# First layer norm's tiles turned to features by transposing transfers on SyncE's queue, in place of TensorE's transposes and the copies out of PSUM

## The chip, the cores and the metric

The kernel runs on the 8 cores of one Trainium2 chip. Each core has its own engines: PE (TensorE, matmuls), DVE (VectorE), ACT (ScalarE), POOL (GpSimd) and SP (SyncE, which here only issues transfers), and 16 DMA engines. The metric is the device time in microseconds (us) of the slowest core. The cores share nothing but the input weights; each computes 1024 tokens.

## What is computed

One layer of a sequence model with a layer norm behind each half, cut to what matters here:

```
x1 = layernorm(x + L0_attn(x))          # L0_attn: rms norm, five projections, a scan, gate, Wout + bias + x
x2 = layernorm(x1 + L0_ffn(x1))         # L0_ffn: h = silu(x1 Wg) * (x1 Wu); y = h Wd
```

Here D = 2048 features, 8192 hidden units in L0_ffn, no learned scale in the layer norm. A core has x1 first as tokens by features (`xln_tm`: 128 tokens on the partitions, 2048 features in a row, bf16), since the norm runs over a token's features; the matmuls of L0_ffn contract over features and need it as features by tokens (`xl`).

## The kernel before

The program is written by hand per engine, in the order in which each engine runs it, with semaphores between the engines.

**The stages.** The projections and the scan take the time up to about 834 us. Then comes the output projection: 8 tiles of 128 tokens (`tt` = 0 to 7), each in four groups (`dc`) of 16 matmuls of 128x512, into six banks of `psA` in turn (`out_part`, L612). DVE adds each group to `ut` (L1199), which holds twice the input plus the bias (L1089), takes its statistics (L1201), and after the fourth group of a tile computes mean and deviation (L1095 to L1106, the root on ACT in L816) and writes the normalised tile to `xln_tm` (L1208), which raises `s_ln`. Then come the first two pairs of hidden blocks, `FIRST`: 8 groups of 16 matmuls (L642), four that read the first 512 tokens (`xl` buffers B11 and B21, called xl_71 and xl_72 in listings), then four that read the last 512 (B12 and B22, xl_75 and xl_74). The rest of L0_ffn's first half (L506, 62 steps of a seven-product scheme whose operands are sums of `xl` buffers, made by DVE in L1128) and its second half (L707) follow.

**Turning a tile.** In `ln_tr(tt)` PE transposes the 16 blocks of 128x128 of a tile into `psB` (L595), eight per bank; DVE copies the lower eight into `xl` (`lower`, L1112) and ACT the upper eight (`upper`, L821). PE does this for tile tt-1 behind the four groups of tile tt, for tile 6 behind the last group of the projection, and for tile 7 behind the second group of `FIRST`. `tiles_in` makes the first and the fifth group of `FIRST` wait for the copies.

**SP's queue.** SP issues, in this order: the bias `bc` (L350), the input tiles `ut` (L354, 1 MB each, two buffers; that of tile tt+2 waits for `s_ln` of tile tt), the stores of the normalised tiles 4 to 7 to `tokens` (L357, 0.5 MB each), and then the stores of hidden values (L360). Transfers of weights are POOL's: the four of `FIRST` (L426) once `s_ln` is 1, the next (L435) once the fifth group of `FIRST` is done.

Of the kernel before, what the change touches and what calls it, by code (L numbers as in the profile page):

```python
# [7 lines left out]
BF16 = mybir.dt.bfloat16  # L8
U8 = mybir.dt.uint8
AF = mybir.ActivationFunctionType  # L10
# [4 lines left out]
NTT = NT // 128  # L15
# [159 lines left out]
def build_program():  # L175
# [5 lines left out]
    d_x = dram("x_own", [NT, D], F32)  # L181
# [14 lines left out]
    d_ln = nc.dram_tensor("tokens1", [4, 128, D], BF16, kind="Internal").ap()  # L196
# [18 lines left out]
    B11, B21, S3, B22, B12, S1, S2 = range(7)  # L215
# [10 lines left out]
    xln_tm = at("xln_tm", [128, NTT, D], BF16, 64)  # L226
    xl = [at(f"xl{i}", [128, 8, 512], BF16, kb) for i, kb in enumerate((96, 104, 132, 168, 160, 180, 188))]
# [33 lines left out]
    sem = nc.alloc_semaphore  # L261
# [14 lines left out]
    s_mm = sem("s_mm")  # L276
    s_ss = sem("s_ss")
    s_rd = sem("s_rd")
    s_tr = sem("s_tr")
    s_sq = sem("s_sq")  # L280
    s_cp = sem("s_cp")
    s_ao = sem("s_ao")
    s_th = sem("s_th")
    s_nm = sem("s_nm")
    s_tl = sem("s_tl")
    s_vo = sem("s_vo")
    s_rt = sem("s_rt")
    s_rb = sem("s_rb")
# [46 lines left out]
    with nc.Block() as block:  # L335

        @block.sync
        def _(sy):
            for n in range(4):
                st = xs[1] if n == 1 else xs[0]  # L340
                for c in range(8):
                    if n >= 2:
                        sy.wait_ge(s_xn, (n - 2) * 32 + 2 * c + 2 if n == 2 else 32 + 2 * c + 2)
                    sy.dma_start(out=st[:, 2 * c:2 * c + 2, :],
                                 in_=d_xf[n // 2][n % 2, :, 2 * c:2 * c + 2, :]).then_inc(s_xs[n % 2][c], 16)
                if n == 0:
                    for dst, src in ((rmv, d_rms), (fbv, d_fb), (gscv, d_gsc), (uscv, d_usc), (idb, d_idb)):
                        sy.dma_start(out=dst[:], in_=src).then_inc(s_c, 16)
            sy.wait_ge(s_gt, 4 * KP)
            sy.dma_start(out=bc[:], in_=d_ob.broadcast_to([128, D])).then_inc(s_bc, 16)  # L350
            for tt in range(NTT):
                if tt >= 2:
                    sy.wait_ge(s_ln, tt - 1)
                sy.dma_start(out=ut[tt % 2][:], in_=d_x[tt * 128:(tt + 1) * 128, :]).then_inc(s_u[tt % 2], 16)  # L354
            for tt in range(4, NTT):
                sy.wait_ge(s_ln, tt + 1)
                sy.dma_start(out=d_ln[tt - 4], in_=xln_tm[:, tt, :]).then_inc(s_xl, 16)  # L357
            for ic in range(KI):
                sy.wait_ge(s_vo, vo_h1(ic))
                sy.dma_start(out=d_hh[ic], in_=hs[ic % 4][:]).then_inc(s_sp[ic % 4], 16)  # L360
            sy.wait_ge(s_vo, VO_DN)
            sy.dma_start(out=bc[:], in_=d_dsc.broadcast_to([128, D])).then_inc(s_bc, 16)
            sy.wait_ge(s_mm, MM_DN)
            sy.wait_ge(s_xl, 64)
            for j in range(4):
                sy.wait_ge(s_sp[j], KI * 4)
            for c in range(8):
                sy.dma_start(out=hh[1][:, 8 * c:8 * c + 8, :],
                             in_=d_hh[8 * c:8 * c + 8].rearrange("k p n -> p k n")).then_inc(s_hr, 16)
            for j in range(4):  # L370
                sy.wait_ge(s_dx, dn(0, 3, j) + 1)
                sy.dma_start(out=xln_tm[:, j, :], in_=d_ln[j]).then_inc(s_xr[j], 16)
            for tt in range(NTT):
                for hb in range(2):
                    sy.wait_ge(s_nm, 2 * tt + hb + 1)
                    sl = slice(hb * 1024, (hb + 1) * 1024)
                    sy.dma_start(out=d_out[tt * 128:(tt + 1) * 128, sl], in_=yb[:, tt % 4, sl]).then_inc(s_st, 16)
            sy.wait_ge(s_st, 32 * NTT)
# [75 lines left out]
        def _(t):  # L454
# [130 lines left out]
                elif bank(g) == 4:  # L585
                    t.wait_ge(s_cs, cs(NQ - 1, "G"))

            def transposes(n, src):

                for hb in range(2):  # L590
                    if n >= 1:
                        t.wait_ge(s_th if hb else s_tl, n)
                    for j in range(8):
                        dc = hb * 8 + j
                        ins = t.transpose(psB[:, hb, :].bitcast(BF16)[:, j * 128:(j + 1) * 128],  # L595
                                          src[:, dc * 128:(dc + 1) * 128], idb[:])
                    ins.then_inc(s_tr, 1)

            def ln_tr(tt):
                t.wait_ge(s_ln, tt + 1)  # L600
                transposes(tt, xln_tm[:, tt, :])

            def tiles_in(n):
                t.wait_ge(s_tl, n)
                t.wait_ge(s_th, n)

            def out_part(tt, dc, k0, k1):
                g = g_out(tt, dc)
                if k0 == 0:
# [16 lines left out]
            for tt in range(1, NTT):  # L626
                for dc in range(4):
                    out_part(tt, dc, 0, KS)
                ln_tr(tt - 1)

            tiles_in(4)
            for d, (b, s, h) in enumerate(FIRST):
                w = 2 * b + s
                if d == 2:
                    ln_tr(NTT - 1)
                if d == 4:
                    tiles_in(NTT)
                t.wait_ge(s_of, w + 1)
                group_free(G_FIRST + d)
                for k in range(16):  # L640
                    x = xl[(B11, B12)[h] if k < 8 else (B21, B22)[h]]
                    ins = t.matmul(psA[:, bank(G_FIRST + d), :], wb[fslot(w)][:, k, :], x[:, k % 8, :],  # L642
                                   start=(k == 0), stop=(k == 15))
                ins.then_inc(s_mm, 1)
# [88 lines left out]
        def _(a):  # L733
# [81 lines left out]
                a.wait_ge(s_vs, vs(n, 2))  # L815
                a.activation(lst[:, i, 1:2], lst[:, i, 0:1], AF.Sqrt).then_inc(s_rt, 1)  # L816

            def upper(n):

                a.wait_ge(s_tr, 2 * n + 2)  # L820
                a.activation(xl[(B21, B22)[n // 4]][:, :, n % 4 * 128:(n % 4 + 1) * 128],  # L821
                             psB[:, 1, :].bitcast(BF16).rearrange("p (a c) -> p a c", a=8), AF.Copy).then_inc(s_th, 1)

            def normalise(tc, j):

                n = NTT + tc * 4 + j
# [3 lines left out]
                    a.activation(yb[:, j, sl], yb[:, j, sl], AF.Identity, bias=lst[:, j, 3:4], scale=lst[:, j, 2:3]).then_inc(s_nm, 1)  # L830

            for tt in range(NTT):
                if tt >= 1:
                    upper(tt - 1)
                ln_root(tt, tt % 4)

            def first(d):
                b, s, h = FIRST[d]
                a.wait_ge(s_mm, MM_OUT + G_FIRST + d + 1)
                a.activation(fg[b][:, HALF[h]], psA[:, BANK[(G_FIRST + d) % NB], :], AF.Silu,  # L840
                             scale=gscv[:, b:b + 1]).then_inc(s_ao, 1)
# [26 lines left out]
                    a.wait_ge(*eaten(r - 2, "C22" if name == "M3" else "C11"))  # L868
                a.activation(u[:], psA[:, bank, :], AF.Copy).then_inc(s_cp, 1)  # L869

            first(0)
            upper(NTT - 1)
            for d in (2, 4, 6):
                first(d)
            a.wait_ge(s_r2, NTT)
            for r in range(NFQ):
# [16 lines left out]
        def _(v):  # L893
# [193 lines left out]
            def residual(tt):  # L1087
                v.wait_ge(s_u[tt % 2], 16 * (tt // 2 + 1))
                v.scalar_tensor_tensor(ut[tt % 2][:], ut[tt % 2][:], 2.0, bc[:], ALU.mult, ALU.add).then_inc(s_r2, 1)  # L1089
# [16 lines left out]
                v.tensor_mul(lst[:, i, 2:3], lst[:, i, 2:3], lst[:, i, 3:4]).then_inc(s_vs, 1)  # L1106
                v.wait_ge(s_vs, b + 6)

            def lower(n):

                v.wait_ge(s_tr, 2 * n + 1)
                v.tensor_copy(xl[(B11, B12)[n // 4]][:, :, n % 4 * 128:(n % 4 + 1) * 128],  # L1112
                              psB[:, 0, :].bitcast(BF16).rearrange("p (a c) -> p a c", a=8)).then_inc(s_tl, 1)

            def take_off(w):

                v.wait_ge(s_w[fslot(w)], fcount(w))
# [73 lines left out]
            for tt in range(NTT):  # L1191
                u = ut[tt % 2]
                i = tt % 4
                v.wait_ge(s_r2, tt + 1)
                for dc in range(4):
                    g = g_out(tt, dc)
                    sl = slice(dc * 512, (dc + 1) * 512)
                    v.wait_ge(s_mm, MM_OUT + g + 1)
                    v.tensor_add(u[:, sl], psA[:, BANK[g % NB], :], u[:, sl]).then_inc(s_vo, 1)  # L1199
                    v.wait_ge(s_vo, VO_END + g + 1)  # L1200
                    v.bn_stats(bst[:, i, dc, :], u[:, sl]).then_inc(s_bn, 1)  # L1201
                if tt >= 1:
                    lower(tt - 1)
                if tt in (5, 6):
                    take_off(2 * (tt - 5))
                    take_off(2 * (tt - 5) + 1)
                ln_chain(tt, i, 4 * (tt + 1))
                v.tensor_scalar(xln_tm[:, tt, :], u[:], agg[:, i, 0:1], lst[:, i, 2:3],  # L1208
                                ALU.subtract, ALU.mult).then_inc(s_ln, 1)
                if tt + 1 < NTT:  # L1210
                    residual(tt + 1)
# [5 lines left out]
                                       ALU.mult, ALU.mult).then_inc(s_vs, 1)  # L1217


            for i in range(4):  # L1220
                lsum(S3, B21, ALU.subtract, B11, i)
            lower(NTT - 1)
            first(1)
            v.wait_ge(s_tl, NTT)
            v.wait_ge(s_th, NTT)
            for i in range(4):
                lsum(S2, B12, ALU.subtract, B22, i)
            first(3)
# [160 lines left out]
```

## Time and profile before

| | us |
|---|---|
| median of 3 runs | 2188.38 (2187.87 to 2188.53) |
| the profiled execution's own time | 2188.79 |
| its span, slowest core (core 7) | 2187.3 |
| spans of all cores | 2184.2 to 2187.3 |
| PE busy in the span | 2135.9 |

The granted clock of PE is 0.994 to 0.998 on every core. The profile page lists busy times per engine, the chain of work that ended last (followed back from the last instruction to what released each step), groups of instructions by line, and transfers. Times in the trace are from the span's start.

### The profile page before, as it was taken

To read this page: it belongs to the slowest core of one execution; us is meant where nothing else is said; L and a number is where in the kernel's file an instruction comes from. 1 tells how busy PE (TensorE), PEld (TensorE's weight loads), DVE (VectorE), ACT (ScalarE), POOL (GpSimd) and SP (SyncE) were. 2 spreads that over 40 slices of the span, in tenths; PEclk is the share of its full clock that TensorE was granted. 3 is DMA by queue.
4 is the path that set the end of the run, shared out by engine and by line. 5 is a ranking of instruction groups with operands and counts; after the bars stand their busy time and mean duration, and the time that the engine had idled before them with its cause. 6 is when DMAs were issued, how large, how long until landed. Compare 5 with 4: busy or idle time off the path is not lost.

```text
span 2187.3 us, 30511 instructions; the slowest of 8 cores (2184.2 to 2187.3 us)
## 1 busy us (share of the span) xinstructions
PE 2135.9 (98%) x10184; PEld 975.9 (45%) x10184; DVE 1355.3 (62%) x2091; ACT 429.2 (20%) x634; POOL 227.1 (10%) x406
## 2 busy tenths in 40 slices
PE   4999999999999999999999999999999999999997
PEld 2444444444444444444444444444444444444443
DVE  4578787667666665876767676767676433333333
ACT  3323222222222220012222222222222100001001
POOL 0000000101010100000000000100000112111110
PEclk9999999999999999999999999999999999999999
DMA  9777656687778765223323232323232574466444
GB/s 250 112 114 130 91 79 93 83 113 101 110 101 115 103 90 141 75 98 107 106 89 107 90 109 87 109 88 109 87 109 89 183 264 148 154 202 222 152 151 150
DMA packets 85509, 268.44 MB, mean 123 GB/s; under 512 B 9328, under 2 KB 25712, under 8 KB 84080
## 3 DMA queue, kind: packets, MB, share of 16 engines
q0 software_dynamic: 57600, 209.74, 43.6%
q1 hardware_dynamic: 27760, 56.75, 8.3%
q8 instruction: 89, 1.46, 0.3%
q14 instruction: 60, 0.49, 0.1%
HBM read 255.97 MB, written 18.87 MB: 126 GB/s over the span
## 4 chain that ended last, share of the span: by engine, by line
PE 92%; DVE 4%; DMA 2%; issue 1%; ACT 0%; SPq 0%; DVEq 0%; ACTq 0%; POOLq 0%
PE psA L506 66%; PE psA L707 19%; PE psA L612 4%; PE psA L490 2%; PE psA L642 1%; DMA xs<-x_pre_fm 1%; DVE xq L912 1%; DMA ut<-x_own 1%; DVE hj L937 1%; DMA wb<-wdn 0%; PE psB L595 0%; DMA bc<-down_sc 0%; DVE xq L918 0%; PE psB L474 0%; DVE tB L997 0%
## 5 line engine op out<-in xcount | busy, mean ns | idle before, releaser
L506 PE MATMUL psA<-xl,fc 128*128 128x512 bf16 x2480 | 555.3, 379 | 0.0
L506 PE MATMUL psA<-xq,wc 128*128 128x512 bf16 x2440 | 547.2, 379 | 4.4 <-ACT tB L788 2.2
L506 PEld LDWEIGHTS psA<-xl,fc 128*128 128x128 bf16 x2480 | 242.7, 98 | 292.6
L506 PEld LDWEIGHTS psA<-xq,wc 128*128 128x128 bf16 x2440 | 238.4, 98 | 293.4 <-issue 6.7
L707 PE MATMUL psA<-wb,hh 128*128 128x512 bf16 x1648 | 360.9, 379 | 1.8 <-DVE yb L1298 1.2
L707 PEld LDWEIGHTS psA<-wb,hh 128*128 128x128 bf16 x1648 | 161.0, 98 | 197.0 <-issue 3.2
L506 PE MATMUL psA<-xl,wb 128*128 128x512 bf16 x992 | 234.2, 379 | 0.0
L506 PE MATMUL psA<-xq,wb 128*128 128x512 bf16 x976 | 230.4, 379 | 0.0
L1124 DVE TENSOR_SCALAR wb<-wb 128x2048 bf16<-128x2048 bf16 x103 | 71.3, 700 | 222.2 <-DMA wb<-wdn 214.5
L506 PEld LDWEIGHTS psA<-xl,wb 128*128 128x128 bf16 x992 | 97.1, 98 | 117.0
L435 POOL DMA_DIRECT2D wb<-wgu x124 | 66.7, 542 | 765.4 <-PE psA L506 350.6
L506 PEld LDWEIGHTS psA<-xq,wb 128*128 128x128 bf16 x976 | 95.2, 98 | 113.8
L1183 DVE TENSOR_TENSOR uB<-uA,psA 128x512 f32<-128x512 f32 x62 | 42.7, 688 | 132.5 <-PE psA L506 132.5
L1153 DVE TENSOR_TENSOR fc<-wb,wb 128x1024 bf16<-128x1024 bf16 x186 | 121.9, 684 | 0.0
L931 DVE TENSOR_TENSOR wc<-wb,wb 128x1024 bf16<-128x1024 bf16 x183 | 119.8, 683 | 0.0
L612 PE MATMUL psA<-wo_a,hg 128*128 128x512 bf16 x448 | 101.4, 379 | 0.0
L451 POOL DMA_DIRECT2D wb<-wdn x103 | 66.1, 642 | 315.3 <-PE psA L707 288.1
L997 DVE TENSOR_TENSOR tB<-tA,psA 128x512 f32<-128x512 f32 x61 | 41.9, 687 | 88.9 <-PE psA L506 88.8
L707 PE MATMUL psA<-wd,hh 128*128 128x512 bf16 x400 | 90.9, 379 | 1.9 <-DVE wb L1124 1.9
L931 DVE TENSOR_TENSOR wc<-wb 128x1024 bf16<-128x1024 bf16 x122 | 80.2, 684 | 16.5 <-DMA wb<-wf 12.4
L1153 DVE TENSOR_TENSOR fc<-wb 128x1024 bf16<-128x1024 bf16 x124 | 82.6, 688 | 10.6 <-DVE wb L1118 10.4
L869 ACT ACTIVATE uA<-psA 128x512 f32<-128x512 f32 x62 | 37.0, 597 | 252.5 <-PE psA L506 252.5
(97 smaller groups left out, 1603.2 us busy)
## 6 DMA issues: line engine op xcount, KB each, us to landing
wb<-wgu POOLq DMA_DIRECT2D x128, 512.0 KB, 4.2
wb<-wdn POOLq DMA_DIRECT2D x103, 512.0 KB, 3.6
wb<-wf POOLq DMA_DIRECT2D x32, 512.0 KB, 9.2
wb<-wzg POOLq DMA_DIRECT2D x32, 512.0 KB, 8.4
wb<-wz POOLq DMA_DIRECT2D x32, 512.0 KB, 8.3
wd<-wdn POOLq DMA_DIRECT2D x25, 512.0 KB, 3.7
xs<-x_pre_fm SPq DMA_DIRECT2D x16, 512.0 KB, 14.9
xs<-x_own_fm SPq DMA_DIRECT2D x16, 512.0 KB, 13.2
```

What stands on the lines that cost most here:

```text
L435: g.dma_start(out=wb[fslot(w)][:], in_=d_gu[2 + r // 2 * 2 + b, r % 2]).then_inc(s_w[fslot(w)], 16)
L451: g.dma_start(out=dst, in_=d_dn[dg, b].rearrange("p a c -> p (a c)")).then_inc(s_wd[n % NDN], 16)
L490: ins = t.matmul(psA[:, g % NB, :], wb[w % 4][:, k, :], x[:, k % 8, :], start=(k == 0), stop=(k == 15))
L506: ins = t.matmul(psA[:, bank, :], w(k), x[:, k, :], start=(first and k == 0), stop=(k == 7), skip_group_check=True)
L612: ins = t.matmul(psA[:, bank(g), :], hg[:, k, tt * 128:(tt + 1) * 128], wo_k(k)[:, dc * 512:(dc + 1) * 512], start=(k == 0), stop=(k == KS ...
L707: ins = t.matmul(psA[:, bk, :], hh[tc][:, 4 * b + k, j * 128:(j + 1) * 128], wd[n % NDN][:, k * 512:(k + 1) * 512], start=(b == 0 and k == ...
L869: a.activation(u[:], psA[:, bank, :], AF.Copy).then_inc(s_cp, 1)
L931: v.tensor_tensor(wc[q % 2][i][:], l, r, op).then_inc(s_cb, 1)
L997: v.tensor_sub(tB[q % 2][:], tA[q % 2][:], psA[:, q % 2, :]).then_inc(s_cs, 1)
L1124: v.tensor_scalar(wd[n % NDN], wd[n % NDN], -128.0, None, ALU.add).then_inc(s_of, 1)
L1153: v.tensor_tensor(fc[r % 2][i][:], l, rr, op).then_inc(s_cb, 1)
L1183: v.tensor_sub(uB[r % 2][:], uA[r % 2][:], psA[:, r % 2, :]).then_inc(s_cs, 1)
```

## The change

The transposes on PE, both copies out of `psB` and their semaphores are gone. SP issues for each normalised tile two transfers that transpose (256 KB each, one per half of the features), from `xln_tm` straight into the `xl` buffers; they count on `s_xt[0]` for tiles 0 to 3 and on `s_xt[1]` for tiles 4 to 7. The first and the fifth group of `FIRST` on PE wait for all eight transfers of their half, and so does DVE ahead of the two blocks of sums that read them. In SP's program the loads of `ut`, the transposing transfers and the stores to `tokens` are now in one loop over the tiles.

```diff
+            residual(0)
+            residual(1)
             for tt in range(NTT):
-                if tt >= 2:
-                    sy.wait_ge(s_ln, tt - 1)
-                sy.dma_start(out=ut[tt % 2][:], in_=d_x[...]).then_inc(s_u[tt % 2], 16)
-            for tt in range(4, NTT):
                 sy.wait_ge(s_ln, tt + 1)
-                sy.dma_start(out=d_ln[tt - 4], in_=xln_tm[:, tt, :]).then_inc(s_xl, 16)
+                if tt + 2 < NTT:
+                    residual(tt + 2)
+                for hb in range(2):
+                    dst = xl[((B11, B21), (B12, B22))[tt // 4][hb]]
+                    sy.dma_start(out=dst[:, :, tt % 4 * 128:(tt % 4 + 1) * 128], in_=xln_tm[:, tt, hb * 1024:(hb + 1) * 1024],
+                                 transpose=True).then_inc(s_xt[tt // 4], 16)
+                if tt >= 4:
+                    sy.dma_start(out=d_ln[tt - 4], in_=xln_tm[:, tt, :]).then_inc(s_xl, 16)
...
             for tt in range(1, NTT):
                 for dc in range(4):
                     out_part(tt, dc, 0, KS)
-                ln_tr(tt - 1)
-
-            tiles_in(4)
+
+            t.wait_ge(s_xt[0], 16 * 8)
             for d, (b, s, h) in enumerate(FIRST):
                 w = 2 * b + s
-                if d == 2:
-                    ln_tr(NTT - 1)
                 if d == 4:
-                    tiles_in(NTT)
+                    t.wait_ge(s_xt[1], 16 * 8)
...
+            v.wait_ge(s_xt[0], 16 * 8)
             for i in range(4):
                 lsum(S3, B21, ALU.subtract, B11, i)
-            lower(NTT - 1)
             first(1)
-            v.wait_ge(s_tl, NTT)
-            v.wait_ge(s_th, NTT)
+            v.wait_ge(s_xt[1], 16 * 8)
             for i in range(4):
                 lsum(S2, B12, ALU.subtract, B22, i)
```

How SP's queue stands around the tiles, before. `ut_125` and `ut_126` are the two input buffers, `tokens` the stores:

```order
10 L354 DMA ut_125<-x_own 128x2048
11 L354 DMA ut_126<-x_own 128x2048
12 L354 DMA ut_125<-x_own 128x2048 [waits s_ln]
13 L354 DMA ut_126<-x_own 128x2048 [waits s_ln]
17 L354 DMA ut_126<-x_own 128x2048 [waits s_ln]
18 L357 DMA tokens<-xln_tm 128x2048 [waits s_ln] x4
```

and SP's queue now, for the first tiles and for tiles 5 and 6:

```order
10 L350 DMA ut_125<-x_own 128x2048
11 L350 DMA ut_126<-x_own 128x2048
12 L350 DMA ut_125<-x_own 128x2048 [waits s_ln]
13 L360 DMA_TRANSPOSE xl_71<-xln_tm 128x8x128
14 L360 DMA_TRANSPOSE xl_72<-xln_tm 128x8x128
15 L350 DMA ut_126<-x_own 128x2048 [waits s_ln]
28 L350 DMA ut_126<-x_own 128x2048 [waits s_ln]
29 L360 DMA_TRANSPOSE xl_75<-xln_tm 128x8x128
30 L360 DMA_TRANSPOSE xl_74<-xln_tm 128x8x128
31 L363 DMA tokens<-xln_tm 128x2048
32 L360 DMA_TRANSPOSE xl_75<-xln_tm 128x8x128 [waits s_ln]
```

Each load of `ut` from the fourth on now stands behind the two transposing transfers of an earlier tile, and each transposing pair from tile 5 on behind a store.

PE's program from the last group of the projection into `FIRST`, before:

```order
550 L612 MATMUL psA<-wo_a,hg 128x512 x14
551 L612 MATMUL psA<-wo_b,hg 128x512 x2
552 L595 MATMUL psB<-idb,xln_tm 128x128 x16
553 L642 MATMUL psA<-xl_71,wb_100 128x512 x8
554 L642 MATMUL psA<-xl_72,wb_100 128x512 x8
555 L642 MATMUL psA<-xl_71,wb_101 128x512 x8
556 L642 MATMUL psA<-xl_72,wb_101 128x512 x8
557 L595 MATMUL psB<-idb,xln_tm 128x128 x16
558 L642 MATMUL psA<-xl_71,wb_102 128x512 x8
```

and now:

```order
544 L599 MATMUL psA<-wo_a,hg 128x512 x14
545 L599 MATMUL psA<-wo_b,hg 128x512 x2
546 L626 MATMUL psA<-xl_71,wb_100 128x512 x8
547 L626 MATMUL psA<-xl_72,wb_100 128x512 x8
548 L626 MATMUL psA<-xl_71,wb_101 128x512 x8
549 L626 MATMUL psA<-xl_72,wb_101 128x512 x8
550 L626 MATMUL psA<-xl_71,wb_102 128x512 x8
```

All eight runs of 16 transposes are gone from PE's program; what is left stands in the order of before.

## Rows read from the trace of the kernel before

**Rows 1.** The page: busy time of each engine, and the chain by engine.

```profile
PE 2135.9 (98%) x10184; PEld 975.9 (45%) x10184; DVE 1355.3 (62%) x2091; ACT 429.2 (20%) x634; POOL 227.1 (10%) x406
PE 92%; DVE 4%; DMA 2%; issue 1%; ACT 0%; SPq 0%; DVEq 0%; ACTq 0%; POOLq 0%
```

**Rows 2.** The chain in order of time: start us, us, what.

```profile
834.73 11.47 DMA ut<-x_own
...
860.75 13.81 PE psA L612 x64
874.57 0.89 PE psB L595 x16
...
948.10 0.89 PE psB L595 x16
948.99 6.91 PE psA L642 x32
955.90 0.89 PE psB L595 x16
956.79 20.72 PE psA L642 x96
977.51 747.66 PE psA L506 x3464
```

**Rows 3.** Timeline of PE at the first transposes: start, us, instruction, [idle before].

```profile
858.65 0.59 PE L612 MATMUL psA<-wo_b,hg 128*128 128x512 bf16 x2
...
859.70 1.05 PE L595 MATMUL psB<-idb,xln_tm 128*128 128x128 bf16 x16 [0.45 <-DVE xln_tm L1208]
```

**Rows 4.** Timeline of DVE: tiles 0 and 1, and tile 7.

```profile
858.21 1.34 DVE L1208 TENSOR_SCALAR xln_tm<-ut,agg,lst 128x2048 bf16<-128x2048 f32 x1
...
861.92 0.69 DVE L1199 TENSOR_TENSOR ut<-psA,ut 128x512 f32<-128x512 f32 x1 [0.17 <-DVE ut L1089]
...
948.21 0.69 DVE L1199 TENSOR_TENSOR ut<-psA,ut 128x512 f32<-128x512 f32 x1 [1.50 <-PE psA L612]
...
949.61 0.67 DVE L1112 COPY xl<-psB 128x1024 bf16<-128x1024 bf16 x1
...
952.23 1.35 DVE L1208 TENSOR_SCALAR xln_tm<-ut,agg,lst 128x2048 bf16<-128x2048 f32 x1
```

**Rows 5.** Groups of instructions by line, 820 to 985 us: busy, mean ns, idle before.

```profile
L821 ACT ACTIVATE xl<-psB 128x1024 bf16<-128x1024 bf16 x8 | 8.2, 1024 | 70.6 <-PE psB L595 70.6
...
L1112 DVE COPY xl<-psB 128x1024 bf16<-128x1024 bf16 x8 | 5.4, 676 | 0.5 <-PE psB L595 0.5
```

**Rows 6.** DMA issues: count, KB each, median us from issue to landing.

```profile
ut<-x_own SPq DMA_DIRECT2D x8, 1024.0 KB, 6.6
...
bc<-out_bias SPq DMA_DIRECT2D x1, 1024.0 KB, 7.8
...
gscv<-gate_sc SPq DMA_DIRECT2D x1, 32.0 KB, 12.4
uscv<-up_sc SPq DMA_DIRECT2D x1, 32.0 KB, 12.1
idb<-ident_bf SPq DMA_DIRECT2D x1, 32.0 KB, 12.6
```

**Rows 7.** Timeline of SP's queue: start of issue, its us.

```profile
7.06 0.64 SPq L348 DMA_DIRECT2D gscv<-gate_sc  x1
7.74 0.73 SPq L348 DMA_DIRECT2D uscv<-up_sc  x1
8.51 0.81 SPq L348 DMA_DIRECT2D idb<-ident_bf  x1
...
834.35 0.33 SPq L350 DMA_DIRECT2D bc<-out_bias  x1
```

**Rows 8.** The four stores to `tokens` (L357).

```profile
DMA to landing us min/median/max: 2.6/6.1/10.2
```

**Rows 9.** Busy time per engine in a stretch, then PE's clock, DMA share, GB/s.

```profile
860.00:875.00 15.00, 15.00 (x89) 7.46 (x87) 13.21 (x20) 1.23 (x2) 2.11 (x4) 1.00 0.70 234
```

More of the change, by code:

```diff
@@ L278, in build_program @@
     s_rd = sem("s_rd")
-    s_tr = sem("s_tr")
+    s_xt = [sem(f"s_xt{j}") for j in range(2)]
     s_sq = sem("s_sq")
@@ L282, in build_program @@
     s_ao = sem("s_ao")
-    s_th = sem("s_th")
     s_nm = sem("s_nm")
-    s_tl = sem("s_tl")
     s_vo = sem("s_vo")
@@ L350, in _, with residual @@
             sy.dma_start(out=bc[:], in_=d_ob.broadcast_to([128, D])).then_inc(s_bc, 16)
+            def residual(tt):
+                sy.dma_start(out=ut[tt % 2][:], in_=d_x[tt * 128:(tt + 1) * 128, :]).then_inc(s_u[tt % 2], 16)
+            residual(0)
+            residual(1)
             for tt in range(NTT):
-                if tt >= 2:
-                    sy.wait_ge(s_ln, tt - 1)
-                sy.dma_start(out=ut[tt % 2][:], in_=d_x[tt * 128:(tt + 1) * 128, :]).then_inc(s_u[tt % 2], 16)
-            for tt in range(4, NTT):
                 sy.wait_ge(s_ln, tt + 1)
-                sy.dma_start(out=d_ln[tt - 4], in_=xln_tm[:, tt, :]).then_inc(s_xl, 16)
+                if tt + 2 < NTT:
[6 more added lines that the diff above has]
+                    sy.dma_start(out=d_ln[tt - 4], in_=xln_tm[:, tt, :]).then_inc(s_xl, 16)
             for ic in range(KI):
@@ L586, in group_free @@
                     t.wait_ge(s_cs, cs(NQ - 1, "G"))
[L588 to L605, printed above, removed]
             def out_part(tt, dc, k0, k1):
@@ L816, in ln_root @@
                 a.activation(lst[:, i, 1:2], lst[:, i, 0:1], AF.Sqrt).then_inc(s_rt, 1)
[L818 to L822, printed above, removed]
             def normalise(tc, j):
@@ L832, in _ @@
             for tt in range(NTT):
-                if tt >= 1:
-                    upper(tt - 1)
                 ln_root(tt, tt % 4)
@@ L869, in f_copies @@
                 a.activation(u[:], psA[:, bank, :], AF.Copy).then_inc(s_cp, 1)
-            first(0)
-            upper(NTT - 1)
-            for d in (2, 4, 6):
+            for d in (0, 2, 4, 6):
                 first(d)
@@ L1107, in ln_chain @@
                 v.wait_ge(s_vs, b + 6)
[L1109 to L1113, printed above, removed]
             def take_off(w):
@@ L1201, in _ @@
                     v.bn_stats(bst[:, i, dc, :], u[:, sl]).then_inc(s_bn, 1)
-                if tt >= 1:
-                    lower(tt - 1)
                 if tt in (5, 6):
```

## The prediction

> **What bounds the kernel now.** I read the page's busy times and its chain of waits first. PE is busy for 98% of the span and stands for 92% of the chain [rows 1], so whatever leaves PE's program leaves the time, unless another engine or a transfer becomes late. Then I read the chain in order of time at the place of the change [rows 2]. Behind each block of 64 projection matmuls (13.81 us) stands a run of 16 transposes of 0.89 us, and the same again ahead of `FIRST` and inside it; from 860.75 us to the end of `FIRST` at 977.51 the chain has no wait at all and nothing but PE in it. So here a microsecond of PE is a microsecond of the kernel, and behind it lie 747.66 us of PE without a wait, so that a gain made here is carried on.
>
> **What is removed.** Eight runs of transposes. Seven cost 0.89 us each on the chain (three of them are in [rows 2], the other four repeat them), 6.23 us. The first costs more, since PE waits for the first normalised tile: the last projection matmul ahead of it ends at 858.65 + 0.59 = 859.24 [rows 3], the next block starts at 860.75 [rows 2], so 1.51 us, of which 0.45 is the wait for `xln_tm` [rows 3]. That wait goes too, because nothing on PE needs tile 0 before `FIRST` any more. Sum: 6.23 + 1.51 = **7.74 us off PE's chain**. The copies of DVE (8 of 0.676 us, 5.4 us) and ACT (8 of 1.024 us, 8.2 us) [rows 5] lie beside PE's work; I count them at nothing. They matter only in that DVE finishes a tile some 0.6 us earlier.
>
> **Is DVE late next?** PE's tile shrinks from 14.70 to 13.81 us. Ahead of tile 7's last addition DVE idled 1.50 us waiting for PE [rows 4]; it loses 0.89 of that and wins the 0.67 of its copy back, so it still idles 1.3 us. At the start it is nearest: DVE's first addition to tile 1 ends at 861.92 + 0.69 = 862.61 [rows 4], and the bank that it frees is wanted by the third group of tile 2, which starts half a block after 859.24, at 866.1. So 3.5 us are left. No new wait on DVE.
>
> **What is added.** SP issues 16 transposing transfers. Nobody waits for them one by one; two things depend on them:
> (a) PE ahead of the fifth group of `FIRST`, DVE ahead of its second block of sums, for tile 7's pair. PE ends the projection at 948.10 - 5.96 (the six runs ahead of it that are gone) = 942.1. DVE normalised tile 7 at 952.23 + 1.35 = 953.58 [rows 4], 5.5 us behind PE's last matmul at 948.10; without the copy of 0.67 it is 4.9, so at 947.0. PE needs the pair at 942.1 + half of the 27.63 us that `FIRST`'s matmuls take (6.91 + 20.72 [rows 2]), at 955.9. The pair has some **8.9 us** from the norm's end to landing. Queued behind the waiting DVE instruction are the second evacuation of `FIRST` and further sums, which PE needs only for the seven-product steps at 942.1 + 27.6; if the pair lands by 955.9, DVE's rows from there on take no more than before.
> (b) The loads of `ut`, which stand on the same queue behind the pair of an earlier tile, and tile 7's pair, which stands behind everything else. From the norm of tile 0 (858.21 + 1.34 = 859.6 [rows 4]) to 955.9 there are 96.3 us. In them the queue must carry six loads of `ut`, eight pairs and three stores. What one more load takes of the queue: `bc` landed at 834.35 + 7.8 = 842.15 [rows 6, 7], the load of `ut` behind it at 834.73 + 11.47 = 846.20 [rows 2], so 4.05 us per 1 MB. For a store I take the shortest landing, 2.6 us [rows 8]. 96.3 - 6 x 4.05 - 3 x 2.6 = 64.2, over eight pairs: the pairs cost nothing as long as one takes no more than **8.0 us** of the queue. Above that, every microsecond per pair costs eight. If each load takes the whole 6.6 us that it needs from issue to landing [rows 6] the limit falls to 6.1.
>
> **What a pair takes** is the unknown: the trace of before has no transfer that transposes. A pair is 512 KB; if the chip moves it as 256-byte rows of 128 features, that is 2048 rows. The bound from below is by bytes: 2.6 us [rows 8], a store of the same size. For many short rows the nearest are three small loads on the same queue, each 128 rows of 256 bytes: `gscv` landed at 7.06 + 12.4 = 19.46, `uscv` at 7.74 + 12.1 = 19.84, `idb` at 8.51 + 12.6 = 21.11 [rows 6, 7]. The one spacing is 0.38 us, the other 1.27 us per 128 rows. Sixteen times that is **6.1 us** or **20.3 us** per pair. I take 6.1, because `uscv` was issued 0.68 us behind `gscv` and still landed only 0.38 behind it, so the queue itself needed no more than that, while `idb` may have been held up by the 512 KB loads around it. It is under both limits of (a) and (b), with 1.9 us to spare in (b); so the added work counts as nothing, covered by the 13.81 us of PE work per tile. If that cover fails it costs as in (b). The issuing itself is SP's, which between tiles has nothing else to do; only if one issue took more than some 4 us would it matter.
> Two pages of the Trainium skill disagree here, and no run yet shows which holds. "VectorE: DVE Perf Modes", section "The three transpose paths", gives 1309 ns for one 128x128 block in bf16 through a transposing transfer; one block after another that is 16 x 1.309 = 20.9 us a pair, and the sum would be the slow rival's below. "DMA: Bandwidth & Descriptors", section "Latency and other measured facts", gives an effective 261 GB/s for transposing transfers, 2.0 us a pair as an estimate, and the sum would be that of my forecast.
> The four weight loads of `FIRST` run from 860 us on, when the DMA engines are already busy to 0.70 [rows 9]; the first pair falls into that stretch. It isn't needed before 942, so I count nothing for it.
>
> **The sum.** 0 added, 7.74 removed. Against the profiled execution's own 2188.79 us that is 2181.05, against the median of the three runs, which is 0.41 lower, 2180.6. I forecast **2180.7**, 0.35% faster.
>
> **The rivals.**
> - *A pair a little over the limit.* At 8.4 to 9.5 us a pair the stall ahead of `FIRST`'s fifth group is 8 x 0.4 = 3.2 to 8 x 1.5 = 12 us, which eats the gain: 2184.0 to 2192.8, about 2188. For it: the limit is near my value, and with loads at 6.6 us it would be 6.1. Against: only a narrow band of prices gives it.
> - *The queue of SP becomes the bound; slower than before.* From about 9 us a pair on, the loads of `ut` come behind the pairs and the pairs behind each other, and PE stands ahead of `FIRST` and at its fifth group. At 12 us a pair: 8 x 4 - 7.7 = +24, 2213. At 20.3: 8 x 12.3 - 7.7 = +91, 2279. For it: the 1.27 us of `idb`, and that a transposition breaks rows into short pieces on one side, where even the small loads had whole rows. By the block time that the Trainium skill's "The three transpose paths" gives, set one after another, it is this case. Against: the same transfers over 16 DMA engines need not follow one another, and 512 KB is little beside what 234 GB/s moved in that stretch [rows 9].
> - *The removal gives nothing*, because PE waits for DVE instead. Against it speak the 1.50 us of idle time and the 3.5 us of spare bank time; 2188, hardly 1 in 50.
>
> **How the numbers follow.** The forecast (a pair under 8.4 us) 0.63; the band and the removal without effect 0.08; the slow rival 0.29, of which 0.17 is above 11 us a pair. A measurement of this kernel can tell about 0.2%, 4.4 us, from no change. So faster 0.63, same 0.08, slower 0.29. The range: below, 2179.5, the forecast and the spread of the three runs; above it must reach into the slow rival until no more than 2 in 10 is left out, that is to 11 us a pair: 8 x 3 - 7.7 = +16.3, 2204.7, taken as 2205.
>
> **What would show it.** In the profile after, PE's timeline from 834 us on should run from one projection group to the next without a gap, `FIRST` should start some 6.9 us earlier than 948.99 and the seven-product steps 7.7 us earlier than 977.51. The row of the transposing transfers should show landing within 9 us. DVE's waits for `ut` should stay at the one of the start. The forecast is wrong if PE has an idle time ahead of `FIRST`'s first or fifth group with the transposing transfer named as its releaser, or if DVE waits for `ut` at tiles 3 to 7; the size of a pair's landing then tells which price was off. It is wrong in another way if the transposing transfers land late and yet PE doesn't wait, or if weight loads beside them (`wb`, L435) land later than before.

## The result and the profile after

| | before | after |
|---|---|---|
| median of 8 runs, us | 2188.15 | 2181.48 |
| profiled execution's span, slowest core, us | 2187.3 | 2179.8 |
| PE busy in the span, us | 2135.9 | 2128.6 |
| PE instructions | 10184 | 10056 |

The ratio is 0.9968, with a 95% interval of 0.9955 to 0.998: 7.0 us faster, from 4.4 to 9.8. Some executions of this and later kernels were slower by some per cent, with a lower granted clock on the cores of one die; the ratios leave these out and the medians hold them (three of the eight here; the other five have a median of 2181.09 us), so kernels are compared by their ratios to the kernel before.

The page of the changed kernel, its busy times, chain and DMA queues (packets, MB, share of 16 engines):

```profile
PE 2128.6 (98%) x10056; PEld 968.9 (44%) x10056; DVE 1350.4 (62%) x2083; ACT 421.9 (19%) x626; POOL 226.5 (10%) x406
...
q1 hardware_dynamic: 44656, 60.94, 9.1%
...
PE 95%; DVE 2%; DMA 1%; issue 1%; SPq 0%; ACT 0%; DVEq 0%; ACTq 0%; POOLq 0%
```

Against [rows 1], PE lost 7.3 us of busy time, DVE 4.9 and ACT 7.3. SP's queue, q1, carried 27760 packets before and now 16896 more, 1056 for each of the 16 transfers. 1024 of them are what 256 KB makes in rows of 256 bytes, so the transfers do move the short rows that the prediction assumed.

The chain between 828 and 985 us, in order of time (start us, us, what), answers to [rows 2]:

```profile
833.99 110.51 PE psA L599 x512
944.49 27.63 PE psA L626 x128
972.12 12.95 PE psA L512 x60
```

From the first projection matmul to the seven-product steps there is nothing but PE's own work: 138.13 us, which is 640 matmuls of 0.216 us. Before, the same stretch was cut by eight runs of transposes. The same places on core 1, first before, where its first run of transposes stands directly behind the matmuls:

```profile
831.86 27.63 PE psA L612 x128
859.49 0.89 PE psB L595 x16
...
977.14 12.95 PE psA L506 x60
```

and after:

```profile
830.19 110.51 PE psA L599 x512
968.32 21.80 PE psA L512 x101
```

Core 1 went from 977.14 - 831.86 = 145.28 us to 968.32 - 830.19 = 138.13, that is 7.15 us less, eight times 0.89. Core 7, on which the prediction worked, gained 0.6 more: its timeline of PE begins the projection at 831.46 before and at 833.82 after, and the seven-product steps at 977.35 and 971.96, so 145.89 against 138.14, 7.75 us. Before, the other seven cores all needed 145.28 or 145.29 us for the stretch, as core 1; after, the eight need 138.13 to 138.35. The span of core 7 fell by 7.5: it spent 7.75 us less in the stretch, reached it 2.4 us later and spent some 2.1 us less behind it. I take the last two for what stages that the change doesn't touch differ by between two executions.

What SP did around tiles 1 and 7 (start of issue, us for the issues of the row):

```profile
872.18 0.33 SPq L350 DMA_DIRECT2D ut<-x_own  x1
872.56 5.36 SPq L360 DMA_TRANSPOSE xl<-xln_tm  x2
...
950.01 2.58 SPq L360 DMA_TRANSPOSE xl<-xln_tm  x2
952.63 0.56 SPq L363 DMA_DIRECT2D tokens<-xln_tm  x1
```

and DVE at tile 7: its last addition, the start of the mean and deviation, the norm, and the wait for the pair:

```profile
944.60 0.69 DVE L1167 TENSOR_TENSOR ut<-psA,ut 128x512 f32<-128x512 f32 x1 [1.19 <-PE psA L599]
...
946.54 0.26 DVE L1069 BATCH_NORM_AGGREGATE agg<-bst 128x2 f32<-128x24 f32 x1 [0.46 <-DVE bst L1169]
...
948.59 1.35 DVE L1174 TENSOR_SCALAR xln_tm<-ut,agg,lst 128x2048 bf16<-128x2048 f32 x1
...
954.51 2.50 DVE L1096 TENSOR_TENSOR xl<-xl,xl 128x1024 bf16<-128x1024 bf16 x4 [1.51 <-DMA xl<-xln_tm]
```

A transposing transfer takes 1.22 to 1.31 us to issue where the queue is empty (two in 2.58), and more behind a load of `ut`, which holds the second one's issue up (two in 5.36). Tile 7 was normalised at 949.94 and both its transfers were there by 954.5: 4.6 us. PE wanted them at 944.49 + 13.82 = 958.3. So 3.8 us were to spare, and the prediction's limit (a) of 8.9 us is 8.4 in this trace. The 0.5 us are the copy out of `psB`, whose removal was to bring the norm forward: from the start of tile 7's last addition to the end of its norm DVE took 953.58 - 948.21 = 5.37 us before and takes 949.94 - 944.60 = 5.34 now. Where the copy stood, DVE now idles for 0.46 us for the statistics that it has just issued. The row of the transfers, from issue to landing, over all 16:

```profile
DMA to landing us min/median/max: 3.1/6.4/12.4
```

The 12.4 us were taken by a transfer of the first pair, issued at 861 together with a load of `ut` and four weight loads. It was wanted 80 us later.

### The profile page after: what moved, and what is told of

Read it like the earlier page. It is cut to its first block, busy times and chain, and to the rows that moved or that the text cites. A ratio compares the mean times of both kernels' runs of the same rounds, so it can differ in the third digit from the quotient of the medians.

```text
span 2179.8 us, 30213 instructions; the slowest of 8 cores (2175.9 to 2179.8 us)
## 1 busy us (share of the span) xinstructions
PE 2128.6 (98%) x10056; PEld 968.9 (44%) x10056; DVE 1350.4 (62%) x2083; ACT 421.9 (19%) x626; POOL 226.5 (10%) x406
## 4 chain that ended last, share of the span: by engine, by line
PE 95%; DVE 2%; DMA 1%; issue 1%; SPq 0%; ACT 0%; DVEq 0%; ACTq 0%; POOLq 0%
PE psA L512 67%; PE psA L691 19%; PE psA L599 5%; PE psA L496 2%; PE psA L626 1%; DMA idb<-ident_bf 1%; DVE xq L886 0%; DMA bc<-down_sc 0%; DVE hj L911 0%; DVE xq L892 0%; PE psB L480 0%; PE psB L469 0%; SPq L342 0%; DMA wb<-wdn 0%; DVE tB L971 0%
```

## The experiments

All are edits of the changed kernel; expectations stand as they were recorded before the runs.

**e1_pe_back: the transposes back on PE, nothing else.**

```diff
             for tt in range(1, NTT):
                 for dc in range(4):
                     out_part(tt, dc, 0, KS)
+                ln_tr(tt - 1)
...
+                if d == 2:
+                    ln_tr(NTT - 1)
```

> The changed kernel with PE's 128 transposes put back at their old places and with their waits for the normalised tile, into psB, where nobody reads them; the copies out of psB stay away, and the transposing transfers fill xl as in the changed kernel. Theory (the gain is PE's transposes alone, the transfers and the missing copies count nothing): the time of the kernel before, ratio 1.000; eight runs of 0.89 us stand again on PE's chain, and from the first projection matmul to the first seven-product matmul a core needs 145.3 us or so again, against 138.1 in the changed kernel. Rival (part of the gain came from DVE and ACT being rid of the copies, or from elsewhere): between the two, 2182 to 2187.

Measured: ratio to the kernel before 0.9998, interval 0.9987 to 1.001. The chain of its slowest core (3), between 828 and 1010 us:

```profile
834.07 27.63 PE psA L607 x128
861.70 0.89 PE psB L599 x16
...
957.74 0.89 PE psB L599 x16
958.63 20.72 PE psA L637 x96
979.35 30.86 PE psA L512 x143
```

979.35 - 834.07 = 145.28 us, as before. The whole gain is PE's 128 transposes. The copies of DVE and ACT, which stayed away here, are worth nothing that this shows, and the 16 transfers cost nothing that it shows: PE's stretch is that of before to 0.01 us, the whole time within the 0.1% of the interval.

**e2_plain: the same 16 transfers without the transposition.**

```diff
-                    sy.dma_start(out=dst[...], in_=xln_tm[:, tt, hb * 1024:(hb + 1) * 1024],
-                                 transpose=True).then_inc(s_xt[tt // 4], 16)
+                    sy.dma_start(out=dst[...], in_=xln_tm[:, tt, hb * 1024:(hb + 1) * 1024]
+                                 .rearrange("p (a c) -> p a c", a=8)).then_inc(s_xt[tt // 4], 16)
```

> The changed kernel with the 16 transfers as plain copies of the same size and places, without the transposition inside each block of 128x128, so what it computes behind them is not the reference's. Theory (the transposing transfers are wholly covered): the time of the changed kernel, ratio to before 0.9965 to 0.997. Rival (transposing slows something down beside it, the loads of ut or of weights): plain copies are faster by 1 us or more. In the trace: the row of the 16 transfers shows what of the 3.1 us of a single transfer's landing and of the 1.22 us of its issue is the transposition's; by the slow rival of the prediction a plain copy would land several times sooner.

Measured: ratio 0.9969 (0.9937 to 1.0001), median 2181.37, the changed kernel's own time. The interval is 7 us wide on either side and couldn't show the rival's 1 us; PE's chain can. It runs without a gap from the first projection matmul at 832.46 to the seven-product steps at 970.60, 138.14 us, as in the changed kernel, so plain copies give PE nothing back. The issue of one, ns min/median/max, the landing of all, and SP's queue at tile 2 and at tile 4's store:

```profile
L360 SPq DMA_DIRECT2D xl<-xln_tm x16: 599/650/712, 859.1 to 949.1; - x16
...
DMA to landing us min/median/max: 3.0/6.8/11.7
...
881.78 0.34 SPq L350 DMA_DIRECT2D ut<-x_own  x1
882.15 1.31 SPq L360 DMA_DIRECT2D xl<-xln_tm  x2
...
908.47 4.01 SPq L362 DMA_DIRECT2D tokens<-xln_tm  x1
```

Against the transposing ones, whose shortest landing was 3.1 us, a single plain copy lands just as late. Alone in the queue, the transposition costs issuing time (0.65 us becomes 1.22) and hardly any landing time, counted from the start of the issue. The 1.27 us a block on which the slow rival was built are excluded, already by the changed kernel's own trace: 8 blocks in 3.1 us, with everything that is fixed in it, leave at most 0.39 us a block. Behind a load of `ut` the plain pair issues in 1.31 us, no slower than without one, where the transposing pair took 5.36; here it is the store behind the pair that is held, 4.01 us in place of 0.72 at tile 6, which has no load ahead.

**e5_order: the load of ut behind the pair.**

```diff
                 sy.wait_ge(s_ln, tt + 1)
-                if tt + 2 < NTT:
-                    residual(tt + 2)
                 for hb in range(2):
                     ...
+                if tt + 2 < NTT:
+                    residual(tt + 2)
```

> The changed kernel with the load of ut for tile tt+2 issued behind tile tt's transposing pair instead of ahead of it. By the prediction's queue the load lands later by one pair's time. If a pair takes about 2.6 us of the queue (two issues of 1.22 to 1.31 us where nothing stands ahead, as tile 7's pair shows), the load lands some 9 us behind the norm instead of 6, DVE wants it some 11.5 us behind the norm, and the time stays that of the changed kernel, ratio 0.9965 to 0.997. If a pair takes 6.1 us, the load lands at 12.7 us and DVE waits for ut at the early tiles by 1 us each, still without a wait on PE. If the time a pair takes behind a load (5.2 to 6.3 us of issuing for the two) is the load's and not the pair's, the pair's issuing here falls to 2.6 us at every tile.

Measured: ratio 0.9968 (0.9955 to 0.998), so the order doesn't matter to the time. SP's queue at two tiles, and DVE where it now waits a second time:

```profile
871.65 2.59 SPq L358 DMA_TRANSPOSE xl<-xln_tm  x2
874.30 0.55 SPq L350 DMA_DIRECT2D ut<-x_own  x1
885.70 2.57 SPq L358 DMA_TRANSPOSE xl<-xln_tm  x2
...
874.00 2.29 DVE L1063 SCALAR_TENSOR_TENSOR ut<-ut,bc 128x2048 f32<-128x2048 f32 x1 [2.43 <-DMA ut<-x_own]
```

A pair's issuing falls to 2.6 us at every tile from the second on, so of the 5.4 us of the changed kernel 2.8 were waiting behind the load. The one new wait of DVE, 2.43 us for tile 2's `ut`, comes where the four weight loads run beside; with a pair at 2.6 us I had expected none. PE doesn't see it: its chain runs from 833.52 to 971.65 without a gap, 138.13 us.

**e3_all_x2 and e3_all_x4: one or three unused pairs per tile ahead of the real one.** `CNT[tt]` is 2 or 6 for every tile; the targets are memory that is idle at that time. Ahead of a tile's unused transfers SP waits until those of the tiles before have landed.

```diff
+                if CNT[tt]:
+                    sy.wait_ge(s_xd, 16 * sum(CNT[:tt])) if sum(CNT[:tt]) else None
+                for k in range(CNT[tt]):
+                    sy.dma_start(out=spare(tt, k), in_=xln_tm[:, tt, k % 2 * 1024:(k % 2 + 1) * 1024],
+                                 transpose=True).then_inc(s_xd, 16)
                 for hb in range(2):
```

> The changed kernel with a second, unused transposing pair per tile (same sources, spare memory as target) issued ahead of the real one. Theory (what a pair takes of the queue is about 2.6 us, not 6.1): two pairs take 5.2 us, under the limit of 8.0, no stall on PE, the time of the changed kernel. Tile 7's real pair lands about 4 x 1.27 + 1.9 = 7.0 us behind the norm, under the 8.4 us that the changed kernel's trace leaves. Rival (a pair takes the 6.1 us of the prediction): two pairs take 12.2, the queue runs behind by 8 x 4.2 = 34 us and the time is about 2215.

> Three unused pairs per tile ahead of the real one. By the prediction's law for the queue with 2.6 us a pair: 8 x 10.4 + 6 x 4.05 + 3 x 2.6 - 96.3 = 19 us of stall on PE at FIRST, and DVE waits for ut from about tile 3 on; time 2181 + 19 = 2200. Rival 1 (only the last tile's transfers matter, loads and transfers overlap in the queue): tile 7's real pair lands 8 x 1.27 + 1.9 = 12.1 us behind the norm, 3.7 us late, 2185. Rival 2 (a pair takes 6.1): 8 x 24.4 + 32 - 96 = 131 us, 2312.

Measured: with two pairs per tile 2181.74 us, ratio 0.9953 (0.9916 to 0.999), no wait on PE, and DVE stood for 4.46 us for tile 7's pair in place of 1.51. With four pairs 2211.23 us (2209.34 to 2212.39), ratio 1.0102 (1.0086 to 1.0118). Of the latter, SP at tiles 0, 6 and 7 (six unused transfers, then the real pair), two stretches of time, and PE at `FIRST`:

```profile
855.77 6.23 SPq L374 DMA_TRANSPOSE spare<-xln_tm  x2
862.05 13.34 SPq L374 DMA_TRANSPOSE xl<-xln_tm  x4
875.43 4.34 SPq L380 DMA_TRANSPOSE xl<-xln_tm  x2
879.88 0.52 SPq L363 DMA_DIRECT2D ut<-x_own  x1
...
957.93 8.66 SPq L374 DMA_TRANSPOSE spare<-xln_tm  x6
966.63 2.72 SPq L380 DMA_TRANSPOSE xl<-xln_tm  x2
...
970.13 8.56 SPq L374 DMA_TRANSPOSE spare<-xln_tm  x6
...
945.00:959.00 14.00, 11.30 (x53) 5.01 (x52) 8.29 (x14) 0.68 (x2) 0.00 (x0) 1.00 1.01 235
959.00:983.00 24.00, 0.49 (x3) 0.00 (x0) 4.82 (x9) 2.07 (x3) 0.00 (x0) 0.56 1.05 214
...
952.42 7.07 PE L646 MATMUL psA<-xl,wb 128*128 128x512 bf16 x32 [2.70 <-DVE ut L1187]
983.63 16.63 PE L646 MATMUL psA<-xl,wb 128*128 128x512 bf16 x64 [24.14 <-DMA xl<-xln_tm]
```

The rows of stretches have the busy time of each engine, then PE's clock, the DMA share and GB/s; the last two rows are PE's timeline. The DMA engines are full, PE stands for 24.14 us at the fifth group of `FIRST`, and before that for 1.0 us in all in the projection and for 2.7 us at the third group of `FIRST`, where DVE was late because `ut` was. The law of the prediction, with 2.6 us a pair, gave 19 us for four pairs; by the ratios it came to 1.34%, 29.3 us, and PE's idle time on the slowest core is 27.8. SP issued without a pause worth the name: tiles 6 and 7, with no load ahead, took it 12.2 and 12.0 us each, tiles 1 to 5 14.6 to 16.0, and tile 0 24.1 (855.77 to 879.88). Rival 2 (6.1 us a pair, 131 us) is out, and so is rival 1 (only the last tile counts, 4 us).

**e4_last_x2 and e4_last_x4: unused pairs ahead of tile 7's only.** `CNT` is 2 or 6 for tile 7 and 0 for the others.

> One unused pair, ahead of tile 7's real pair only. It measures the slack ahead of FIRST's fifth group and what a transfer behind transfers takes. With 1.27 us per further transfer the real pair lands 7.0 us behind the norm, no wait on PE, DVE waits for it about 4 us instead of 1.5. If a transfer takes 3.1 us one after the other (its landing alone), the pair lands 12.4 us behind and PE stands for 4 us.

> Three unused pairs ahead of tile 7's real pair only. With 1.27 us per further transfer the real pair lands 12.1 us behind the norm and PE stands for 3.7 us ahead of FIRST's fifth group, time 2185; this is the price of lateness one for one, without anything queued up from earlier tiles. If the time is that of the changed kernel, the slack was larger than the 8.4 us read from its trace; if it is several us above 2185, a transfer takes more than its issue.

Measured: 2180.22 us, from one execution, for the first; 2188.09 us and a ratio of 0.9997 (0.9987 to 1.0007) for the second, so that three unused pairs in one place eat the whole gain. The chain of `e4_last_x4` at tile 7, with the last of its eight transfers, then stretches around PE's idle time (columns as above), and PE's timeline:

```profile
947.57 1.36 DVE xln_tm L1194
948.99 1.22 SPq L374
...
957.05 1.30 SPq L380
958.39 3.22 DMA xl<-xln_tm
...
943.50:957.30 13.80, 13.79 (x64) 6.06 (x62) 6.91 (x14) 2.86 (x4) 0.00 (x0) 1.00 0.53 101
957.30:962.00 4.70, 0.01 (x1) 0.04 (x2) 0.23 (x1) 0.00 (x0) 0.00 (x0) 0.80 1.06 248
962.00:966.00 4.00, 4.00 (x10) 1.42 (x11) 4.00 (x7) 0.00 (x0) 0.00 (x0) 0.50 0.07 24
966.00:970.00 4.00, 4.00 (x17) 1.67 (x16) 3.74 (x7) 0.69 (x1) 0.53 (x1) 0.88 0.05 16
970.00:974.00 4.00, 4.00 (x20) 1.83 (x19) 1.39 (x2) 0.00 (x0) 0.53 (x1) 1.00 0.55 153
...
961.99 16.42 PE L646 MATMUL psA<-xl,wb 128*128 128x512 bf16 x64 [4.70 <-DMA xl<-xln_tm]
```

The last transfer landed at 961.61, 12.7 us behind the norm at 948.92; with one unused pair it was there 7.3 us behind (DVE's wait), with none 4.6. So a further pair adds **2.7 us**, one issue of 1.3 us per transfer. PE stood for 4.7 us. The time rose by 6.3 us by the ratios (0.9997 against 0.9968), 2.6 more than the stall of 3.7 that was expected, and the stretches show why: behind the idle time the granted clock was 0.50, the lower of PE's two levels, and the 64 matmuls took 16.42 us in place of 13.98 (as many ahead of it), 2.4 us more. Stall and slower matmuls are 7.1 us on this core, which agrees with 6.3 within the intervals.

**e6_plain_x4: four pairs per tile as plain copies.** The edit is that of e2_plain on e3_all_x4.

> The kernel with three unused pairs per tile, with every transfer of a pair a plain copy of the same size, so that blocks aren't turned and the output is another. There the four pairs of a tile took 10.7 us of SP's issuing and the DMA engines were busy to 1.0; the time rose to 2211. Theory A (what fills up is the DMA engines, by rows of 256 bytes, transposed or not): the engines stay full and the time is about the same, 2205 to 2212. Theory B (what fills up is SP's issuing, 1.34 us per transposing transfer against 0.65 us for a plain one): four pairs take 5.2 us, and PE waits little, 2181 to 2186. Between: both.

Measured: 2185.83 us, ratio 0.9983 (0.9973 to 0.9994). That is within theory B's range, at its upper end, and 3.3 us above the changed kernel by the ratios, where the four transposing pairs cost 29.3. SP at tiles 6 and 7, a stretch of time, and PE, all on its slowest core (3):

```profile
945.28 4.75 SPq L374 DMA_DIRECT2D spare<-xln_tm  x6
...
953.46 4.52 SPq L374 DMA_DIRECT2D spare<-xln_tm  x6
...
945.00:959.00 14.00, 11.26 (x53) 4.90 (x50) 8.28 (x17) 2.86 (x4) 0.00 (x0) 1.00 1.02 339
...
963.25 15.39 PE L644 MATMUL psA<-xl,wb 128*128 128x512 bf16 x64 [6.99 <-DMA xl<-xln_tm]
```

The DMA engines are full in both kernels, as theory A had it (1.02 here, 1.05 there), but at tiles 6 and 7, which have no load beside them, they move 339 GB/s plain and 214 transposing, and a tile's four pairs and store take 953.46 - 945.28 = 8.2 us plain and 970.13 - 957.93 = 12.2 transposing. Earlier, with loads beside them, the difference is smaller: 209 to 289 GB/s against 192 to 222 in stretches of 20 us from 860 to 940. PE's wait is 0.5 to 7.0 us by core, against 22.7 to 24.5. So the transposition costs throughput once the queue is loaded, and most of the 29.3 us are its price. Whether the DMA engines or SP's issuing was the tighter in e3_all_x4 isn't settled: SP issued one every 1.34 us and the engines were full at that rate. Part of the wait here is the edit's own: at six of the tiles SP stood for 0.3 to 0.5 us until the unused transfers before had landed, in e3_all_x4 at one.

**e7_quarters: four transfers of 128 KB per tile in place of two.**

```diff
-                for hb in range(2):
-                    ... in_=xln_tm[:, tt, hb * 1024:(hb + 1) * 1024], transpose=True)
+                for qb in range(4):
+                    ... in_=xln_tm[:, tt, qb * 512:(qb + 1) * 512], transpose=True)
```

> The changed kernel with four transposing transfers of 128 KB per tile in place of two of 256 KB. If a transfer's issue on SP (1.22 to 1.31 us) goes by its blocks, four take 2.6 us again with some 0.65 us each; if it goes by the instruction, four take 5 us and tile 7's last lands some 6.9 us behind the norm instead of 4.4, still under 8.4. The time stays that of the changed kernel, 2180 to 2183.

Measured: 2182.5 us, from one execution. SP at tile 7:

```profile
948.13 5.13 SPq L360 DMA_TRANSPOSE xl<-xln_tm  x4
```

The issue goes by the instruction, 1.28 us for half as many blocks. DVE had the last quarter 6.5 us behind the norm, still within the 8.4. By my estimate a cut into eight would not be: four more issues of 1.28 us make 11.6 us. No run shows it.

## Why the prediction came out as it did

It forecast 2180.7 us and 0.35% faster; it is 2181.48 and, by the ratio, 0.32%. The mechanism held: PE's transposes left the time and the transfers were covered. Two terms of it were mis-sized, the first run of transposes and the time that a pair takes of the queue. Point by point:

- **PE is the bound, and its transposes come off the time one for one.** Shown: e1_pe_back puts them back and the kernel of before returns, 0.9998.
- **The size of the gain, 7.74 us.** The seven runs of 0.89 us hold on every core. The first run's 1.51 us was mis-sized for the kernel as a whole: it was read from the slowest core of one execution, where `ut` had landed late enough to hold up the first normalised tile, and held there (7.75 us). On the seven other cores the first run costs the 0.89 us of all others, and on core 1 the gain is 7.15. That is 0.6 us too much; the measured 7.0 agrees with 7.15, though its interval does not tell the two apart.
- **The copies beside it, at nothing.** Shown by the same run: without them and with the transposes, the time of before.
- **DVE not late next.** Right, PE never waits for it. Its idle time ahead of tile 7's last addition is 1.19 us, against the 1.3 worked out. But the copy's removal was to bring a tile's norm forward by some 0.6 us, and at tile 7 it brought 0.03 (5.37 us became 5.34): DVE idles there for its own statistics instead. So limit (a) was 8.4 us and not 8.9.
- **What a pair takes of the queue, 6.1 us.** This step missed, on the safe side. It was taken from the spacing of small loads, 0.38 us per 128 rows; e4_last_x2 and e4_last_x4 give 2.7 us per pair, which is 0.17 us per 128 rows. The small loads were the wrong neighbour: they were issued 0.7 us apart behind other traffic. The lower bound by bytes, 2.6 us, came close, but by luck: the 2.7 us are two issues of SP, 1.3 us each, and an issue takes 1.28 us for half the bytes too (e7_quarters). That 6.1 rather than 20.3 us was chosen rested on one spacing of 0.38 us, which says nothing of transposing transfers, and the same doubt gave the slow rival its 0.29.
- **The limit of the pairs.** The law (six loads, three stores and eight pairs in 96.3 us) puts the limit at 8.0 us. Two pairs per tile, 5.4 us, cost nothing, and four, 10.7 us, cost 29.3. So the limit lies between 5.4 and 10.7; nothing nearer to 8.0 was run. With 10.7 in it the law gives 21.4. Of the remaining 8 us 2.7 are PE's lower clock (16.63 against 13.98). The rest, and more, lies in tile 0, which took 24.1 us of SP's queue where the law has 10.7 + 4.05 = 14.75. The four weight loads run beside it, for which the prediction counted nothing; that they are the cause is likely and not shown. At tiles 1 to 3 the law is near, 14.6 to 15.9 us, and at tiles 4 and 5 it has too much, 17.35 with a store where 15.7 and 16.0 were taken. The mechanism is as stated, with PE idle most of all at the fifth group of `FIRST`, and DVE waiting for `ut`.
- **The order of the queue.** The prediction counted the loads of `ut` as in danger behind the pairs. At a real pair's 2.7 us they aren't, in either order (e5_order).
- **The clock.** The price of lateness was counted as the stall alone. e4_last_x4 shows that behind 4.7 us of stall the next 64 matmuls took 2.4 us more.
- **What would show it.** PE ran without a gap, and counted from the start of the projection `FIRST` began 6.9 us earlier and the seven-product steps 7.75, as foretold. DVE's waits for `ut` stayed at one, and the weight loads landed no later than before (a median of 3.7 us from issue to landing against 4.2). The sign of a landing within 9 us did not hold: the first pair took up to 12.4 us, beside the weight loads, and it didn't matter, since nothing wanted it yet. What mattered was tile 7's pair, and that was there 4.6 us behind the norm.

On the Trainium skill: its "VectorE: DVE Perf Modes", "The three transpose paths", has 1309 ns per 128x128 block. e4_last_x4 shows 16 blocks in 2.7 us when they follow one another, 0.17 us a block, so as a price per block in a stream, which is how the slow rival took it, it is too much by a factor of eight. The figure of the Trainium skill's "DMA: Bandwidth & Descriptors", "Latency and other measured facts", 261 GB/s, by my estimate 2.0 us a pair, is nearer: 512 KB (524288 bytes) in 2.7 us is 194 GB/s. The measured price decides in both cases.

## What to carry to other kernels

Where PE is the bound and layout work sits in its program, transposing transfers between the two layouts cost nothing, here, as long as two things hold: the last one lands inside work that doesn't need it (here 4.6 us from the tile's norm, 8.4 us of cover), and all of them fit the queue (here two pairs per 13.8 us of PE's work, each of two transfers of 256 KB, cost nothing, and four cost 29 us). Use few large transfers, since here the issue was paid per instruction. And look at all cores before counting the gain: the slowest core of the profiled execution can have a wait that the others don't have.

## What the runs showed of the hardware that I had not expected

- With nothing ahead in the queue a transposing transfer of 256 KB landed as soon as a plain one, 3.1 against 3.0 us, but issued in 1.22 us against 0.60 to 0.71, and one of 128 KB took 1.28 to issue too.
- With the queue loaded and no other traffic beside it, the DMA engines, full in both cases, moved 214 GB/s transposing and 339 GB/s plain.
- After 4.7 us of idle time PE worked at the lower of its clock levels for about 5 us (0.50 over the first 4 us, 0.88 over the next, 1.00 after), and the 64 matmuls there took 2.4 us more. The surcharge did not grow with the stall: in e3_all_x4, where PE stood for 22.7 to 24.5 us by core, the 64 matmuls behind it took 1.5 to 2.7 us more, and in e6_plain_x4, on the core that stood for 7.0 us, 1.4.
- A load of 1 MB ahead in the queue held up what was issued behind it, but not every transfer alike: two transposing ones took 5.36 us of SP's time behind it and 2.58 without, two plain ones 1.31 either way, and then the store behind these took 4.01. The runs don't show what it is that fills up.
